# Late weight pieces on VectorE between masks, and four smaller moves, in a two-layer graph attention kernel

## The edit

Pieces 4 to 7 are made by VectorE: each product stands between two masks, at tiles 19 to 45 (`PRODUCT_AT`), and each low part at tiles 31, 39, 47 and 55 (`LOW_AT`). GpSimd keeps pieces 0 and 1. The product for the bias moves from the fifth unit of group 1 to the last unit of group 0, what depends on it moves forward, and GpSimd's two additions of the biases to x stand at units 2 and 6 of group 1 instead of 6 and 7. The sums on W and `a` (`make_wa`, four parts) move from units 19 to 22 of group 1 to units 26 to 29. Each load of a row of `a` is two of 256 KB; the second waits for three more steps (one more for the load of pass 4), and both add to one semaphore, for which the first step of a pass waits in full.

```diff
--- before.py
+++ after.py
@@ -113,11 +113,9 @@
     for tg in range(1, NG):
         for i, job in enumerate((("K", tg, 0), ("K", tg, 1), ("V", tg, 0), ("V", tg, 1))):
             jobs.append((job, 8 * (tg - 1) + 2 + 2 * i, 2))
-    jobs += [(("Q", 1, 0), 26, 2), (("Q", 1, 1), 28, 2)]
+    jobs += [(("Q", 1, 0), 26, 2), (("Q", 1, 1), 28, 2), (("bias", 0, 0), 31, 1)]
     for g in range(1, NG):
         at = [(("T1", g - 1, 0), 6, 1), (("T1", g - 1, 1), 7, 1), (("Wo", g - 1, 0), 9, 2), (("Wo", g - 1, 1), 11, 2)]
-        if g == 1:
-            at += [(("bias", 0, 0), 4, 1)]
         if g >= 2:
             at += [(("T2", g - 2, 0), 4, 1), (("T2", g - 2, 1), 5, 1), (("AB", g - 2, 0), 13, 2),
                    (("AT", g - 2, 0), 16, 1)]
@@ -189,9 +187,11 @@
 
 
 PIECES = [(h, t, PT) for h, t in ((0, 0), (1, 0), (0, PT), (1, PT), (2, 0), (2, PT), (3, 0), (3, PT))]
-BY_VECTOR = (2, 3)
+BY_VECTOR = (2, 3, 4, 5, 6, 7)
 EARLY_PIECES = 2
 W_HIGH_AT = {14: 2, 17: 3, 28: 4, 36: 5, 44: 6, 52: 7}
+PRODUCT_AT = {19: (4, 0), 22: (4, 1), 26: (5, 0), 29: (5, 1), 34: (6, 0), 37: (6, 1), 42: (7, 0), 45: (7, 1)}
+LOW_AT = {31: 4, 39: 5, 47: 6, 55: 7}
 FIT_AT = {15: 0, 20: 1, 43: 2, 59: 3}
 
 LAST_LOW = max(r for r, (h, t, n) in enumerate(PIECES) if t == 0)
@@ -544,10 +544,12 @@
 
                 h, t0, _ = PASSES[i]
                 half = t0 // HT
-                if i >= 2:
-                    sp.wait_ge(s_st, M_AT[i - 2, NT - 1] + 1)
-                src = a_dram[2 * half:2 * half + 2, h, :].partition_broadcast(P)
-                sp.dma_start(a_bc[:, i % 2, :].rearrange("p (g n) -> p g n", g=2), src).then_inc(s_abc[i % 2], DMA)
+                for q in range(2):
+                    if i >= 2:
+                        sp.wait_ge(s_st, M_AT[i - 2, NT - 1] + 1 + (q if i == 4 else 3 * q))
+                    src = a_dram[2 * half + q:2 * half + q + 1, h, :].partition_broadcast(P)
+                    sp.dma_start(a_bc[:, i % 2, q * GROUP:(q + 1) * GROUP].rearrange("p (g n) -> p g n", g=1),
+                                 src).then_inc(s_abc[i % 2], DMA)
 
             def load_x1(i):
 
@@ -676,8 +678,8 @@
                 g, u = divmod(k, PER_G)
                 if not low_by_vector(k):
                     low0(k)
-                if g == 1 and u in (6, 7):
-                    add_biases(0, u - 6)
+                if g == 1 and u in (2, 6):
+                    add_biases(0, u // 4)
                 if u in (30, 31) and 1 <= g < NG - 1:
                     add_biases(g, u - 30)
                 if g >= 1 and u in (15, 27):
@@ -1118,7 +1120,7 @@
                 if jt == KNOWN and p < EARLY:
                     act.wait_ge(s_ab, NG)
                 if jt == 0:
-                    act.wait_ge(s_abc[i % 2], DMA * (i // 2 + 1))
+                    act.wait_ge(s_abc[i % 2], 2 * DMA * (i // 2 + 1))
                 if m >= 4:
                     act.wait_ge(s_g, m - 3)
                 at = t0 % HT * P
@@ -1584,12 +1586,12 @@
                     low(ENDED_AT[k - 1])
                 if k == 22:
                     spread_bv()
-                if k == PER_G + 5:
+                if k == PER_G:
                     finish_bias(("bias", 0, 0))
-                if k == PER_G + 9:
+                if k == PER_G + 8:
                     less_bias()
-                if 19 <= k - PER_G < 23:
-                    make_wa(k - PER_G - 19)
+                if 26 <= k - PER_G < 30:
+                    make_wa(k - PER_G - 26)
             add0(UNITS - 5)
             invert0(UNITS - 4)
             low0(UNITS - 1)
@@ -1638,6 +1640,10 @@
             products_low(3)
             for m in range(16, len(SEQ)):
                 mask1(m)
+                if m in PRODUCT_AT:
+                    product(*PRODUCT_AT[m])
+                if m in LOW_AT:
+                    products_low(LOW_AT[m])
                 beside1(m)
             scale1(LAST)
             elu(LAST)
```

## What the kernel has to compute

```python
# layer 0: attention, softmax within chunks of 256 neighbours, residual, norm
q, k, v = x @ Wq.T + bq, x @ Wk.T + bk, x @ Wv.T + bv      # 4 heads of 64
scores = clip(einsum('bhnd,bhjcd->bhnjc', q, kc) / 8, -10, 10)
scores = where(adj == 0, -10, scores)
ctx = einsum('bhnjc,bhjcd->bhnd', softmax(scores, -1), vc)
y = layernorm(ctx @ Wo.T + bo + x) * gamma + beta
x = layernorm(x + y)
# layer 1: graph attention with additive scores
Wh = (x @ W).reshape(8, 2048, 4, 64)
e = s_src[:, :, None, :] + s_dst[:, None, :, :]            # Wh . a_src, Wh . a_dst
e = where(e > 0, e, 0.2 * e)
alpha = softmax(where(adj != 0, e, -inf), axis=2)
h = elu(einsum('bijh,bjhd->bihd', alpha, Wh))
x = layernorm(x + h)
```

## Where the time went without the edit

| what | value |
| --- | --- |
| median of 3 runs | 580.44 us (577.25 to 594.0) |
| the profiled execution's own time | 581.81 us |
| its span, slowest core (the 8 cores: 570.3 to 580.0) | 580.0 us |
| PE busy | 506.9 us, 87% |
| PEld busy | 421.1 us, 73% |
| DVE busy | 478.9 us, 83% |
| ACT busy | 466.1 us, 80% |
| POOL busy | 306.0 us, 53% |
| chain that ended last, by engine | PE 47%, ACT 19%, DVE 19%, issue 10%, DMA 3% |
| masks of 1024 columns (line 1486, 144 of both widths) | 95.4 us, mean 694 ns |
| loads of `a` (adj_in<-a_scratch, 8 of 512 KB) | 7.1 us from issue to landing |

### One profiled run, no edit

One profiled execution on the slowest core, in us unless ns is written; L12 is line 12 of the kernel. 1 busy time (PEld: TensorE's weight loads), 2 busy tenths in 40 slices (PEclk: granted clock), 3 DMA queues, 4 the chain that ended last, 5 costly groups with the idle time before them and its releaser, 6 DMA issues.

```text
span 580.0 us, 21529 instructions; the slowest of 8 cores (570.3 to 580.0 us)
## 1 busy us (share of the span) xinstructions
PE 506.9 (87%) x9166; PEld 421.1 (73%) x9166; DVE 478.9 (83%) x884; ACT 466.1 (80%) x931; POOL 306.0 (53%) x206
## 2 busy tenths in 40 slices
PE   4999899888878899879898978789949999999992
PEld 3677677565646567657676656679949999999992
DVE  1688888889999988899889897676866888999975
ACT  1588888886878997889997978867975989988693
POOL 0366557587986978898968995730141400000101
PEclk9999999999979999999999998999999999999997
DMA  6742535521323422123431120110140332110013
GB/s 199 181 111 57 128 75 135 119 88 41 109 69 78 103 83 75 40 73 110 98 88 38 50 51 15 37 38 2 21 58 3 91 73 62 40 35 9 3 40 108
DMA packets 32239, 41.13 MB, mean 71 GB/s; under 512 B 2640, under 2 KB 20752, under 8 KB 32144
## 3 DMA queue, kind: packets, MB, share of 16 engines
q1 hardware_dynamic: 30864, 39.23, 26.7%
q10 hardware_dynamic: 1280, 0.53, 0.4%
HBM read 29.23 MB, written 4.23 MB: 58 GB/s over the span
## 4 chain that ended last, share of the span: by engine, by line
PE 47%; ACT 19%; DVE 19%; issue 10%; DMA 3%; SPq 1%; DVEq 0%; POOL 0%; ACTq 0%; POOLq 0%
PE ps L934 12%; PE ps L886 9%; PE ps L939 7%; PE ps L867 7%; DVE room L1432 7%; ACT room L1032 5%; ACT room L1125 4%; ACT ps L1072 4%; PE ps L767 4%; PE ps L810 4%; DMA room<-room 2%; DVE room L1486 2%; DVE room L1457 2%; PE ps L771 2%; DVE edge L1237 2%
## 5 line engine op out<-in xcount | busy, mean ns | idle before, releaser
L605 POOL TENSOR_TENSOR room<-room 128x1024 f16<-128x1024 f32 x111 | 215.4, 1949 | 89.3 <-ACT room L1032 88.9
L886 PEld LDWEIGHTS ps<-room 128*128 128x128 bf16 (+1 forms) x4096 | 140.9, 99 | 61.8 <-issue 43.1
L1032 ACT ACTIVATE room<-room,consts 128x1024 f32<-128x1024 f32 x128 | 149.0, 1164 | 43.7 <-DVE room L1432 43.0
L934 PE MATMUL ps<-room 128*128 128x130 bf16 (+3 forms) x2048 | 168.4, 213 | 8.9 <-issue 4.2
L886 PE MATMUL ps<-room 128*128 128x65 bf16 (+1 forms) x4096 | 147.5, 195 | 32.5 <-DVE room L1457 26.4
L1432 DVE SCALAR_TENSOR_TENSOR room<-ps,clip_hi 128x1024 f32<-128x1024 f32 x128 | 154.8, 1210 | 17.8 <-PE ps L867 15.8
L1125 ACT ACTIVATE room<-adj_in,ab 128x1024 bf16<-128x1024 f32 (+1 forms) x144 | 141.0, 1046 | 20.9 <-DVE room L1486 20.1
L939 PE MATMUL ps<-room,edge 128*128 128x65 bf16 (+1 forms) x1536 | 137.4, 194 | 4.3 <-issue 4.3
L934 PEld LDWEIGHTS ps<-room 128*128 128x128 bf16 x2048 | 130.4, 98 | 14.4 <-issue 9.9
L867 PE MATMUL ps<-room 128*128 128x512 f16 x512 | 133.0, 383 | 2.4 <-DMA room<-room 1.7
L939 PEld LDWEIGHTS ps<-room,edge 128*128 128x128 bf16 x1536 | 118.5, 97 | 1.1 <-issue 1.1
(11 more groups left out here) (116 smaller groups left out, 494.8 us busy)
## 6 DMA issues: line engine op xcount, KB each, us to landing
adj_in<-adjT SPq DMA_DIRECT2D x32, 512.0 KB, 4.2
room<-room SPq DMA_DIRECT2D x32, 128.0 KB, 2.4
adj_in<-a_scratch SPq DMA_DIRECT2D x8, 512.0 KB, 7.1
xt_wh<-xT SPq DMA_DIRECT2D x4, 512.0 KB, 6.3
xk<-x SPq DMA_DIRECT2D x4, 512.0 KB, 4.7
x_scratch<-xk SPq DMA_DIRECT2D x4, 512.0 KB, 4.0
xt_wh<-x_scratch SPq DMA_DIRECT2D x4, 512.0 KB, 3.7
room<-room SPq DMA_DIRECT2D x28, 64.0 KB, 2.5
```

The lines of the kernel that those rows point to most:

```text
L605: nc.gpsimd.tensor_tensor(probs_lo[:, k % LOWS, :, :], probs[:, k % PROBS, :, :], probs_hi[:, k % PROBS, :, :], ALU.subtract).then_inc(s_l ...
L886: last = nc.tensor.matmul(ps[:, context_bank(k), t * DV:t * DV + width], p[:, slot, j, t * P:t * P + P], v[:, c, h, j, :], start=(j == 0 a ...
L934: last = nc.tensor.matmul(o[:, 0:DX if both else DV], g_bufs[:, m % 4, tok], w[:, h, jt, 0:DX if both else DV], start=first, stop=False, s ...
L1032: nc.scalar.activation(probs[:, k % PROBS, :, :], probs[:, k % PROBS, :, :], ACT.Exp, scale=0.125, bias=consts[:, 0:1]).then_inc(s_e0, 1)
```

## Forecast, written ahead of the run

VectorE was taken to bound the first layer and TensorE the second layer's attention. From 580.4 us, 2 (sums on W and a), 1.5 (halved loads) and 0.5 (pieces) came off: 576.4; predicted 576.5 us, range 569 to 584.

## Measured

Run time went down by 0.69%.

The changed kernel took 576.3 us (median of 13 runs; the kernel before beside it 581.19 us). Ratio to the kernel before: 0.9931, with a 95% interval of 0.9907 to 0.9955, so about 4.0 us less (2.6 to 5.4); that is clear of the noise, and small.

What follows compares the result with a forecast made beforehand.

Steps and rivals of the forecast that it cites:

- The sums on W and a: Layer 0, group 1: four products no longer beside GpSimd's residual work, 3.8 us of VectorE back; 2 us counted for crowding.
- The halved loads: Second layer: TensorE's 4.31 us stand after a broadcast of a gets shorter or rarer with halves; 1.5 us counted.
- The pieces: Second layer's attention: 10.5 us new VectorE work, about 4.4 plus perhaps 1.5 us back; 0.5 us gain in the sum.
- The other side: Second layer: inserted operations and scaling exhaust four mask buffers, most of 10.5 us reaches TensorE, stand stays: about 586 us.

## Looking back

### Why the prediction was right in its sum and wrong in one term

The kernel got 4.0 us faster (580.4 to about 576.4; forecast 576.5). The main cause is that two things stopped holding TensorE up in layer 1, worth about 6 us together when each is run alone, and a third move gave 3.7 us back. The first is that TensorE waited for its own next instructions behind loads of 512 KB of `a`: with these loads halved alone, the two halves apart, the kernel took 0.9936 of the time before (3.7 us less). The second is that GpSimd's work stretched VectorE's masks: with pieces 4 to 7 on VectorE alone it took 0.996 (2.3 us less). With only the sums on W and `a` moved it took 1.0064 (3.7 us more), with only the bias and its additions moved 0.9999. The intervals of the first two overlap, so which of them is the larger is not settled.

- **The sums on W and a: wrong, in direction.** The prediction counted 2 us of gain: 3.8 us of a busy VectorE would come back, since the four products would no longer be stretched by GpSimd's residual work, and crowding in the new place would take some of it. Neither held. With this move alone the products went from 5.4 to 3.4 us in all on one core, 2.0 less, while conversions of the adjacency that nobody moved went from 3.6 to 5.7, so that VectorE was busy for 43.6 us where it had been 41.9: the stretching had moved to other instructions. And the stretch that the work left took 3.4 us less and the one that it entered 6.5 us more, because there VectorE was busy for 25.33 of 25.5 us while TensorE was busy for 17.46. The prediction had seen that the place was crowded, and took off too little.
- **The halved loads: right in kind, too small.** The prediction gave 1.5 us, by a stand of TensorE of 4.31 us on one core. Measured were 3.7. In the trace of the kernel before, 4 of 8 cores had a stand of 1.1 to 3.3 us ahead of the same matmul, and core 3 a second one of 4.5, and the packet with the next instructions arrived 1.3 to 1.5 us before each of them ended. With the halves three steps apart, in three kernels, no core of 24 had one. The time is that of the slowest core, and in the profiled execution that was the one with the long stands: in tiles 12 to 56 of layer 1 it took 69.7 us where the median core took 64.0, and with the halves both took 64.0.
- **The pieces: right in kind, too small.** The prediction put the new work at 10.5 us and what comes back at about 6, and half a microsecond of gain on the path. What came back was 9.6 us (57 masks 45.7 to 38.0 us, the scaling 1.9 us less), and 2.3 us of it reached the time, since the two gaps of TensorE of 1.7 us behind the scaling of passes 0 and 1 shrank or went. When GpSimd did its old share again beside the changed kernel, storing it where nobody reads, the stretch of tiles 12 to 56 took 70.1 us instead of 62.0. The loss is in VectorE being slowed, not in who makes a piece. The Trainium skill, "SBUF — State Buffer", section "SBUF: two separate sides", describes a port pair that VectorE (with two inputs in SBUF) and GpSimd take in turns, each for a whole instruction. The trace agrees: a mask has both inputs in SBUF and took 687 ns alone and 1.71 us on the mean beside GpSimd, up to 2.66, while an instruction of the same engine with one input in PSUM took 558 ns beside it and 556 alone.
- **The other side: did not come.** The prediction's 586 us needed the four mask buffers to run out. A loss of that size came only when GpSimd's work and the new work met (the run just named, 6.2 us above the kernel before on the median of cores 4 to 7, 3.1 on the slowest of them).
- **The bias and the additions: not in the sum.** Alone they took 2.4 us out of units 32 to 48 of layer 0 on the median core and nothing out of the time that can be measured.
- **A new gap.** With the pieces moved, alone or with the rest, TensorE stands for 1.7 us ahead of pass 4 on all cores: the low part of piece 7 (1.23 us) stands right ahead of the scaling of pass 2, and from mask 55 to mask 56 it is 5.1 us where it was 4.0. The prediction did not have it.

So the total, 4.0 us forecast and 4.0 measured, comes from terms of which one had the wrong sign and two were about 2 us too small. They cancelled, and that is luck: the four parts alone multiply to 2.4 us of gain, and the other 1.6 us lie within their intervals.

### What to carry to other kernels

Before moving work to another place, look at what VectorE's and TensorE's busy times are in the stretch that it enters, not only at what it costs where it is: a cheaper instruction in a full stretch cost 3.7 us here. Where two engines slow each other, moving an instruction out of the way can hand the slowing to its neighbour, as with the conversions here; taking the other engine's work away ended it (9.6 us on VectorE for four pieces). With 8 cores and the slowest as the metric, compare all cores at the same instruction: the slowest core's stands of 3.3 and 4.5 us made its stretch 5.7 us longer, while stands of under 1.7 us, in the place of a gap that came later anyway, cost nothing.

### What the runs showed of the hardware that was not expected

- Ahead of mask 28 TensorE stood for 1.1 to 3.3 us with its masks made, always ahead of the same matmul (5874 in the records), on 3 to 5 of 8 cores in four kernels with loads of 512 KB, on none of 24 with two of 256 KB three steps apart, on 2 of 8 with both at once. Two cores had a second stand, of 2.7 and 4.5 us, 127 matmuls later, and one, with both halves at once, another of 1.15 us 254 later. Each of these 21 stands ended 1.2 to 1.5 us after a packet of 16 KB of the instructions' queue had arrived, and with whole loads the packet ahead of matmul 5874 set out up to 7.5 us after the load was issued, with halves apart at most 3.1. That TensorE waits for instructions there is shown by this; what in the load holds them back is not.
- Behind 7 of the 10 of these stands that were over 2 us the granted clock was 0.5 (1.2 GHz) for 3.4 us; on core 3 of the kernel before from 434.1 us, where TensorE had stood since 430.5. With it, stands of 2.65 to 2.8 us made tiles 12 to 56 longer by 2.9 to 3.1 us on three cores; one of 2.4 without it by 1.0.
- A mask beside GpSimd took 1.71 us on the mean and 687 ns without it; instructions of VectorE with an input in PSUM took the same time with and without GpSimd beside them (558 and 556 ns).
- In one and the same kernel the start of a mask behind the one before agreed to 0.1 us over all eight cores for nearly all tiles of the stretch; the exceptions were the stands and what came right behind them.
